# A chunked scan, its constant table and its convolution recast: chunk of 128 tokens, constants by TensorE, activations as the stationary operand

## The diff under test

The chunk of the scan becomes the whole group of 128 tokens. `states_of` has one state per group, two batches in the upper and two in the lower 64 partitions of one bank; VectorE multiplies this bank by `mixw` in PSUM and folds it into `ym` directly, so that `st`, the ScalarE copy of it and the old `ym` product are gone. The constant term is put by TensorE into the PSUM banks of `y_of` ahead of the carried part (`constants_of`), and `p_tab`, its four ScalarE copies and the 33 GpSimd adds are gone. The statistics use `bn_aggr` into PSUM instead of arithmetic on the parts of `bn_stats`; the first layer norm runs three steps ahead instead of two, and in place in `h`; the loops of the sweep are unrolled. The convolution has the activations (128 tokens x 64 group-batches of a channel) as stationary operand and a 128x128 matrix of taps, read reversed, as moving operand; ScalarE copies each bank to `yT`, TensorE transposes it, and VectorE adds it. The taps come from a table of 256 words a channel, read with one word's shift per partition, one slot of 8 channels per bank in a ring of 7 slots. The loads of the three gate tables are issued after the last transposes of the convolution.

```diff
-SLOT_CHANS = 16
-SLOTS = 2
+SLOT_CHANS = 8
+SLOTS = 7
+TURN_RING = 3
+TURN_LAG = 2
+AHEAD = 3
...
 SyncE
-            for q, t in ((GA, ga_t), (GB, gb_t), (GAB2, gab2_t)):
-                rows(q, t, gates_in)
...
+            sp.dma_start(kern_d.rearrange("(k p) d -> p k d", p=P), kpad[:, :, :]).then_inc(k_out, 16)
...
-                for half in range(2):
-                    src = toep_d[:, slot * SLOT_CHANS:(slot + 1) * SLOT_CHANS, :]
-                    sp.dma_start(toep[half * HALF:(half + 1) * HALF, ring, :, :], src).then_inc(toep_in[ring], 16)
+                src = bass.AP(tensor=kern_d.tensor, offset=slot * SLOT_CHANS * KROW,
+                              ap=[[1, P], [KROW, SLOT_CHANS], [1, P]])
+                sp.dma_start(toep[:, slot % SLOTS, :, :], src).then_inc(toep_in[slot % SLOTS], 16)
...
+            sp.wait_ge(turned_mm, CONV_BANKS)
+            for q, t in ((GA, ga_t), (GAB2, gab2_t), (GB, gb_t)):
+                rows(q, t, gates_in)
...
 GpSimd
-                    pool.tensor_tensor(z[:, 1 - par, :, :], z[:, 1 - par, :, :], a_t[:, :, :], ALU.mult).then_inc(za_done, 1)
+                    pool.tensor_tensor(group(h, k), group(h, k), a_t[:, :, :], ALU.mult).then_inc(za_done, 1)
...
-            pool.wait_ge(p_done, G // B)
-            for n in range(CONV_BANKS):
-                for part, gs in enumerate(by_parts(n)):
-                    hc = h[:, gs, :, conv_chans(n)]
-                    pc = p_tab[:, gs, conv_chans(n)].unsqueeze(2).to_broadcast([P, gs.stop - gs.start, B, BANK_CHANS])
-                    pool.wait_ge(conv_added, n + 1 + part)
-                    pool.tensor_tensor(hc, hc, pc, ALU.add).then_inc(p_added, 1)
             pool.wait_ge(gates_in, 48)
...
 ScalarE
-                act.copy(st[bot, par, :, :], z_bank(par)[bot, :, :]).then_inc(st_done, 1)
...
-                act.copy(p_tab[:, r * B:(r + 1) * B, :], by_batch((fo, f1)[r % 2])).then_inc(p_done, 1)
...
+            for n in range(CONV_BANKS):
+                act.wait_ge(conv_mm, n + 1)
+                if n >= TURN_RING:
+                    act.wait_ge(turned_mm, n + 1 - TURN_RING)
+                act.copy(yT[:, n % TURN_RING, :], conv_bank(n)).then_inc(conv_out, 1)
...
 VectorE
-                    aggregate(kinds(t), bn_both, parts_both, mv_both, ve_both, t + 3)
+                    v.wait_ge(bn_both, t + AHEAD + 1)
+                    for which in range(2)[kinds(t)]:
+                        for b in range(B):
+                            last = v.bn_aggr(mv_ps[:, which, b, :], bn[:, which, b, :])
+                    last.then_inc(mv_both, 1)
+                    v.wait_ge(mv_both, t + AHEAD + 1)
+                    v.tensor_scalar(ve[:, kinds(t), :], mv_ps[:, kinds(t), :, 1], EPS, None, ALU.add).then_inc(ve_both, 1)
...
-                    v.scalar_tensor_tensor(st[top, 1 - par, :, :], st[top, par, :, :], d_g[:, 0:1], z_bank(par)[top, :, :],
-                                           ALU.mult, ALU.add).then_inc(carried, 1)
+                    v.tensor_tensor(bank, bank, over_pair(mixw[:, :]), ALU.mult).then_inc(mixed, 1)
...
+                    v.scalar_tensor_tensor(ym[:, (k + 1) % 2, :, :], ym[:, k % 2, :, :], d_g[:, 0:1], bank,
+                                           ALU.mult, ALU.add).then_inc(carried, 1)
...
-                    v.scalar_tensor_tensor(nmr[:, par, kinds(t), :], mv[:, 0, kinds(t), :], -0.5, rstd[:, par, kinds(t), :],
-                                           ALU.mult, ALU.mult).then_inc(nmr_both, 1)
-                if live(t - 2):
-                    v.tensor_tensor(ym[:, par, :, :], st[:, par, :, :], over_batches(mixw[:, :]), ALU.mult) \
+                    v.scalar_tensor_tensor(nmr[:, par_of(t), kinds(t), :], mv_ps[:, kinds(t), :, 0], -1.0,
+                                           rstd[:, par_of(t), kinds(t), :], ALU.mult, ALU.mult).then_inc(nmr_both, 1)
...
 TensorE
+            def constants_of(k):
+                if k >= 2:
+                    pe.wait_ge(y_added, k - 1)
+                for b in range(B):
+                    last = pe.matmul(by_batch(y_banks(k))[:, b, :], f_all[0:HALF + 1, k, :], mixb[0:HALF + 1, :],
+                                     start=b % 2 == 0, stop=True, skip_group_check=True)
...
-                for b in range(B):
-                    last = mm(z_bank(par)[:, b, :], w_z[:, :], group(zh, k)[:, b, :], True, True)
+                for rows, bs in ((top, slice(0, PAIR)), (bot, slice(PAIR, B))):
+                    last = mm(z_bank(k)[rows, :], w_z[:, :], zh[:, k, bs, :].rearrange("p b c -> p (b c)"), True, True)
...
-                for b in range(B):
-                    last = mm(by_batch(f1)[:, b, :], e_y[:, :], ym[:, par, b, :], True, True)
+                pe.wait_ge(carried, k)
+                for i, rows in enumerate((top, bot)):
+                    last = pe.matmul(y_banks(k)[:, i, :], e_y[rows, :], ym[rows, k % 2, :, :].rearrange("p b c -> p (b c)"),
+                                     start=False, stop=True, skip_group_check=True)
...
-                    for half in (top, bot):
-                        last = mm(conv_bank(n)[half, col:col + TILES], toep[half, ring, place, :],
-                                  zh[half, :, :, c].rearrange("p g b -> p (g b)"), True, True)
+                for j in range(BANK_CHANS):
+                    half, pair = (top, bot)[j % 2], j // 2
+                    last = mm(conv_bank(n)[half, pair * P:(pair + 1) * P],
+                              zh[:, :, :, n * BANK_CHANS + j].rearrange("p g b -> p (g b)"),
+                              reversed_taps(toep[:, n % SLOTS, j, :]), True, True)
...
+            def turn(n):
+                pe.wait_ge(conv_out, n + 1)
+                if n >= TURN_RING:
+                    pe.wait_ge(conv_added, n + 1 - TURN_RING)
+                for pair in range(BANK_CHANS // 2):
+                    rows = slice(pair * P, (pair + 1) * P)
+                    last = pe.transpose(turned_bank(n)[:, rows], yT[:, n % TURN_RING, rows], ident[:, :])
+                last.then_inc(turned_mm, 1)
```

More of the change, by code:

```diff
@@ L51, in adaln_block @@
     CONV_BANKS = C // BANK_CHANS
+    PAIR = B // 2
+    KROW = 2 * P
     assert N == HALF and B * C == 2 * BANK and KB == 2 and G % 4 == 0 and 2 * HALF == P
@@ L65, in adaln_block @@
         h = tile(ctx, "h", [P, G, B, C])
-        p_tab = tile(ctx, "p_tab", [P, G, C])
+        turned = ExitStack()
+        yT = tile(turned, "yT", [P, TURN_RING, BANK])
+        w_raw = tile(turned, "w_raw", [P, 2, BANK])
+        turned.close()
         ga_t = tile(ctx, "ga_t", [P, B, C])
@@ L173, in adaln_block @@
         a_in, gates_in, mod_columns_in = sem("a_in"), sem("gates_in"), sem("mod_columns_in")
-        x_in = [sem("x_in0"), sem("x_in1")]
+        x_in = [sem(f"x_in{k}") for k in range(G)]
         toep_in = [sem(f"toep_in{s}") for s in range(SLOTS)]
@@ L232, in kinds @@
         def kinds(t):
-            return slice(0 if live(t + 2) else 1, 2 if live(t) else 1)
-        FIRST_STEPS = dict(first=2, last=G + 2, full_from=4, full_to=G - 3)
+            return slice(0 if live(t + AHEAD) else 1, 2 if live(t) else 1)
+        LAST_STATE = G - 2
         STEPS = dict(first=-1, last=G + 1, full_from=2, full_to=G - 3)
@@ L281, in zfT_block, with z_bank, y_banks, over_pair @@
             return fo[:, k, b * P:(b + 1) * P]
-        def z_bank(par):
-            return by_batch((acc, tr)[par])
+        def z_bank(k):
+            return acc[:, k % 2, :]
+        def y_banks(k):
+            return (tr, fo)[k % 2]
+        mv_ps = f1[:, 1, 0:4 * B].rearrange("p (w b s) -> p w b s", w=2, b=B)
+        def over_pair(t):
+            return t.unsqueeze(1).to_broadcast([P, PAIR, C])
         def over_batches(t):
@@ L316, in _, with load_x @@
         def _(sp):
[L317 to L322, removed]
+            def load_x(k):
+                sp.dma_start(group(h, k), dram_group(x_g, k)).then_inc(x_in[k], 16)
             with nc.allow_non_contiguous_dma(reason="columns of a few hundred words, once"):
@@ L362, in _ @@
             for k in range(4, 6):
-                load_x(k, k % 2)
+                load_x(k)
             sp.wait_ge(mod_rows, 1)
@@ L373, in _ @@
                         sp.dma_start(t[:, k, :], src).then_inc(mod_columns_in, 16)
[L375 to L384, removed]
-            sp.wait_ge(k_ready, 1)
[L386 to L390, removed]
-            def load_toep(slot):
-                ring = slot % SLOTS
-                for half in range(2):
-                    src = toep_d[:, slot * SLOT_CHANS:(slot + 1) * SLOT_CHANS, :]
-                    sp.dma_start(toep[half * HALF:(half + 1) * HALF, ring, :, :], src).then_inc(toep_in[ring], 16)
-            sp.wait_ge(k_out, 16 * KB)
-            sp.wait_ge(wf_split, 1)
-            sp.wait_ge(p_done, G // B)
+            for k in range(6, 10):
+                load_x(k)
+            sp.wait_ge(k_ready, 1)
```

(223 more changed lines are left out.)

111 lines of the change are left out of this document (41 added, 70 removed).

## What the kernel has to compute

```python
def _s4d(u, log_tau, log_dt, mix, D):
    B, C, T = u.shape
    tau = jax.nn.softplus(log_tau)
    dt = jax.nn.softplus(log_dt)
    t = jnp.arange(T, dtype=jnp.float32)
    E = jnp.exp(-(tau * dt)[:, None] * t[None, :])
    K = mix @ E                                   # C x T taps
    n = 2 * T
    Uf = jnp.fft.rfft(u, n=n, axis=-1)
    Kf = jnp.fft.rfft(K, n=n, axis=-1)
    y = jnp.fft.irfft(Uf * Kf[None], n=n, axis=-1)[..., :T]
    return y + D[None, :, None] * u
...
h = _layernorm(x, axis=-1) * (1 + ca) + sa
x = x + ga * _L0_attn_ref(h, ...)      # layernorm, _s4d, residual, layernorm, fc1, gelu, fc2
h = _layernorm(x, axis=-1) * (1 + cb) + sb
x = x + gb * _L0_ffn_ref(h, ...)
```

## Baseline

| what | value |
|---|---|
| median of three runs | 726.94 us (726.21 to 729.24) |
| span of the profiled execution | 726.1 us |
| setup, up to the first bn of the sweep's step 1 | 0 to about 44.6 us |
| sweep, then convolution, then main loop's first matmuls | to 191.7 us, to 261.2 us, from 272.4 us |
| VectorE busy in the 30 us from 110 to 140 us | 29.46 us |
| TensorE busy there, its granted clock | 19.16 us, 0.73 of full speed |
| GpSimd busy there | 20.91 us |
| TensorE in the 20 us from 220 to 240 us, its clock | 19.45 us, 1.00 |
| four banks of the convolution (chain of waits, at 213.97 us) | 3.75 us |
| four 128x128 transposes in the convolution (chain, at 217.72 us) | 0.59 us |
| TensorE, 128x256 matmul records of `zh,w_z`, mean; 128x512 of the fp32r `g_hi,fc_hi` | 443 ns; 404 ns |
| highest rate of all DMA in one of 40 slices | 253 GB/s |
| last add of the convolution to the first rstd of the main loop | 261.2 to 263.4 us |

### One profiled run, no edit

The page is one execution under the profiler, slowest core; times in us unless marked ns, Lnnn a source line. Parts: engine busy times, 40 slices in busy tenths (PEclk is TensorE's granted clock), DMA queues, the critical chain, the costliest instruction groups (busy, mean ns, idle before and its releaser), DMA issues.

```text
span 726.1 us, 12220 instructions
## 1 busy us (share of the span) xinstructions
PE 621.3 (86%) x4331; PEld 546.2 (75%) x4331; DVE 581.7 (80%) x1085; ACT 333.6 (46%) x618; POOL 309.1 (43%) x185
## 2 busy tenths in 40 slices
PE   4565555757799849999999999999999999999984
PEld 0453444545688848898998998999999999999973
DVE  3689999999534336789899899889889889889864
ACT  0746555556001023356456346346346446456423
POOL 3456666663245631125324334334334334334333
PEclk9567887687989968999999999999999999999996
DMA  7639930000356420001011011011011011012101
GB/s 214 178 92 248 253 76 0 0 0 0 79 143 161 130 74 1 1 1 59 6 53 58 16 42 58 20 38 58 24 34 58 27 31 58 29 30 59 31 28 59
DMA packets 58167, 45.81 MB, mean 63 GB/s; under 512 B 24205, under 2 KB 55570, under 8 KB 58138
## 3 DMA queue, kind: packets, MB, share of 16 engines
q1 hardware_dynamic: 56778, 45.41, 22.2%
q10 hardware_dynamic: 1360, 0.01, 0.1%
HBM read 32.79 MB, written 12.61 MB: 63 GB/s over the span
## 4 chain that ended last, share of the span: by engine, by line
PE 66%; DVE 18%; DMA 6%; issue 5%; POOL 2%; ACT 1%; DVEq 1%; SPq 1%; ACTq 0%; POOLq 0%
PE ps L1004 36%; PE ps L1151 25%; DVE bn L731 6%; PE ps L1129 4%; DMA toep<-toep_d 3%; DVE nmr L765 3%; DVE mv L721 2%; DMA h<-in_L_attn_x_dram 1%; DVE h L761 1%; DVE ym L771 1%; DMA mod_d<-modr 1%; POOL rstd L493 1%; DMA sa_t<-mod_d 1%; DVEq L731 1%; DVE mv L725 0%
## 5 line engine op out<-in xcount | busy, mean ns | idle before, releaser
L653 ACT ACTIVATE gel<-ps,fc1b_c 128x512 f32<-128x512 f32 x128 | 87.7, 686 | 194.9 <-PE ps L1004 127.0
L1151 PE MATMUL ps<-fc_hi,hid_hi 128*128 128x256 f32 x512 | 145.5, 284 | 0.2
L1151 PE MATMUL ps<-fc_lo,hid_hi 128*128 128x256 f32 x512 | 144.2, 282 | 0.0
L1151 PE MATMUL ps<-fc_hi,hid_lo 128*128 128x256 f32 x512 | 143.2, 280 | 0.0
L527 POOL TENSOR_TENSOR xr<-s,xr 128x1024 f32<-128x1024 f32 (+1 forms) x17 | 38.7, 2276 | 171.5 <-DVE s L948 171.5
L1004 PE MATMUL ps<-g_hi,fc_hi 128*128 128x512 f32 x256 | 103.3, 404 | 3.5 <-DVE g_lo L896 3.5
L920 DVE CAST hid_hi<-gel 128x512 fp32r<-128x512 f32 x128 | 81.8, 639 | 27.5 <-ACT gel L653 27.0
L1004 PE MATMUL ps<-g_hi,fc_lo 128*128 128x512 f32 x256 | 101.5, 396 | 0.0
L1004 PE MATMUL ps<-g_lo,fc_hi 128*128 128x512 f32 x256 | 101.4, 396 | 0.0
L1151 PEld LDWEIGHTS ps<-fc_hi,hid_hi 128*128 128x128 f32 x512 | 96.3, 188 | 4.6 <-DVE hid_lo L896 1.1
L1151 PEld LDWEIGHTS ps<-fc_lo,hid_hi 128*128 128x128 f32 x512 | 96.3, 188 | 3.4
(11 more groups left out here) (134 smaller groups left out, 1261.2 us busy)
## 6 DMA issues: line engine op xcount, KB each, us to landing
h<-in_L_attn_x_dram SPq DMA_DIRECT2D x16, 512.0 KB, 5.7
toep<-toep_d SPq DMA_DIRECT2D x32, 256.0 KB, 4.1
xr<-in_L_attn_x_dram SPq DMA_DIRECT2D x16, 512.0 KB, 4.4
out_dram<-tb SPq DMA_DIRECT2D x15, 512.0 KB, 3.2
toep_d<-kpad SPq DMA_DIRECT2D x2, 2048.0 KB, 12.2
w_raw<-in_L_attn_fc_w_dram SPq DMA_DIRECT2D x8, 256.0 KB, 4.1
wm<-in_L_wmod_dram SPq DMA_DIRECT2D x1, 1024.0 KB, 8.3
wm<-in_L_wmod_dram SPq DMA_DIRECT2D x1, 512.0 KB, 4.0
```

Of the source, the lines that this page charges most:

```text
L653: act.activation(gel[:, m % 2, :], f1[:, m % 2, :], ACT.Gelu, bias=fc1b_c[:, m:m + 1]).then_inc(gelu_done, 1)
L1151: last = pe.matmul(by_batch(acc)[:, b, :], g[:, ring, b * P:(b + 1) * P], w[:, m, :], start=m == 0 and n == 0 and b % 2 == 0, stop=m == MB ...
```

## A guess before measuring

VectorE was taken to bound the sweep, TensorE and slot reads alternately the convolution. Sweep steps -21, shorter tail -5, convolution +5 and late gate tables +5 sum to -16 us, so 711 us, range 692 to 730 us.

## Measured

New time over old: 1.0084, so slower.

The changed kernel takes 733.22 us (median of four runs, 733.12 to 734.91) against 727.34 us of the kernel before in the same comparison: a ratio of 1.0084, with a 95% interval of 1.006 to 1.0107. It is slower by about 6 us, where 711 us were forecast.

The account below looks back on a forecast made before the run.

Parts of the forecast that it names:

- its step loses 1.2 us by halved operands and more by nmr: Sweep: VectorE's state update and mixw product halve to 512 elements, nmr reads PSUM; 9.4 us a step becomes 7.9 us.
- stand just behind VectorE: Sweep: GpSimd's 7 us a step and TensorE's serial constants, states and y keep the gain from being much more.
- the sweep gains 21 us: Sweep: 1.5 us less a step over some 14 full steps, 21 us in all.
- its tail 5 us: End of the sweep: one state less and no copy give about 5 us more gain.
- The convolution gets 5 us longer: Convolution: gets no shorter; 74 us taken, against 69 us before, 5 us more.
- the forecast 1.6 to 2.5 us: Convolution: estimated TensorE time for a bank, eight float32 matmuls and four transposes, against 0.94 us before.
- the 253 GB/s taken as the highest: Convolution: best rate seen, at which 25 slots and 2 MB of weights after the preload need 60 us.
- The forecast total of 15 MB: Convolution: data read in shifted 512-byte pieces, taking 115 us if reads reach only about 130 GB/s.
- GpSimd's adds of constants were off the path: GpSimd's adds of constants, removed by the change, were taken as off the path.
- the late gate tables cost 5 us: Start of the main loop: 1.5 MB of gate tables stand before GpSimd's first rstd, 5 us lost.
- The prediction's way to the other side: Convolution: shifted 512-byte reads at about 130 GB/s lose 45 us, giving about 747 us; chance of slower 0.16.
- (-21 -5 +45 +5): Terms with slow tap reads: sweep steps -21, sweep tail -5, convolution +45, late gate tables +5 us.

## Looking back

### Why the prediction was wrong

The main cause of the outcome is the place of the constant term in the sweep. TensorE's constants matmuls stand between y and the states that the next step's product on VectorE waits for, and TensorE was granted 1.2 GHz in the whole sweep. A step became a ring of 0.71 + 0.76 us on VectorE and 2.08 + 3.71 + 1.93 us on TensorE, 9.28 us with its gaps, where VectorE had needed 9.33 us before. With the constants issued behind the states, and nothing else changed in the program, the kernel took 687.67 us instead of 733.22 us; the granted clock rose with it, to 0.77 and 0.66 in two stretches of 30 us.

- **VectorE sets the pace of the sweep, and its step loses 1.2 us by halved operands and more by nmr, 1.5 us in all.** Right, and more than forecast: VectorE's busy time fell from 29.46 to 20.42 us of 30, some 2.8 us a step.
- **TensorE's serial constants, states and y, and GpSimd, stand just behind VectorE, so a step comes to 7.9 us and the sweep gains 21 us, its tail 5 us.** This is the step that failed. TensorE's three pieces alone, 7.72 us at the lower clock, would have fitted into 7.9 us: where the constants stood behind the states and the clock was at 1.2 GHz, a step did take 7.63 us. But in the changed order these pieces do not run beside VectorE's work. VectorE's product and sum stand in the same ring, 1.47 us more, which with the gaps makes 9.28 us. The stretch of the sweep gained 1.5 us, not 26. GpSimd was taken rightly as a bound: once TensorE is out of the way it sets 6.35 us a step.
- **The clock was not spoken of.** It was 0.73 in the sweep before, with TensorE busy for 19.16 of 30 us, and 0.50 after, with 25.25 us. One extra matmul a step, in the gap in which TensorE waits for VectorE, brought it to 1.00 and the kernel, otherwise as changed, to 695.87 us. At the higher clock the ring is no longer the limit, so either remedy, the new order or the extra matmul, suffices, and the loss needed both the order and the clock. Why the extra matmul raised the clock stays open.
- **The convolution gets 5 us longer, 74 us.** The sign was wrong by a little: 67.9 us after 69.5. A bank takes TensorE 1.39 us and its transposes 0.59 us, inside the forecast 1.6 to 2.5 us, but the loads (taps in 512-byte pieces, with weights among them) moved 293 to 308 GB/s in 20 us stretches, not the 253 GB/s taken as the highest. TensorE, not the DMA, set this stage: it was busy for all of the 20 us. That the slots double was misread; a slot had 512 KB before too, for 16 channels, and it is the bytes per bank that double. The forecast total of 15 MB does not suffer by it.
- **GpSimd's adds of constants were off the path; the late gate tables cost 5 us.** Right: 7.4 us instead of 2.2 us from the convolution's last add to the main loop's first power -1/2 (rstd). Moving the wait for these tables to their first use brought the kernel to 728.98 us, level with the kernel before within 0.3%.
- **The setup was left out of the sum.** It became 4.4 us longer up to the sweep's step 2. A cast and a subtraction on VectorE, over 128x512 elements, that stretched from 0.42 and 0.69 us to 2.48 and 2.72 us beside GpSimd's modulations make 4.1 us; around them gains and losses of about 2 us each, nmr's among them, nearly cancel. That the two wait for GpSimd is read from the times at which they end; no run took it away.

The prediction's way to the other side, tap loads at about 130 GB/s, did not happen; by its own terms (-21 -5 +45 +5) it comes to 751 us, not to the 747 us given. The kernel became slower because the gain that should have paid for the tables and the setup did not come.

### What to carry to other kernels

When an engine that sets the pace is relieved, add up the ring that closes through the other engines, each piece at the lower clock that the profile has shown, before counting the relief as gain; busy shares do not show it, since here VectorE, TensorE and GpSimd were at 68, 84 and 65% and the step still took 9.28 us. Work that hangs on no result of the step belongs behind the piece that the next engine waits for. A wait for data belongs where the data are read, not at the head of a loop whose first operations do without them.

### What the runs showed of the hardware

- TensorE's granted clock was not always higher in a busier stretch. It was 0.73 at 64% busy before, 0.50 at 84% in the changed sweep, 0.50 over 18.55 us without a gap with the constants behind the states, and, with the extra matmul a step, 1.00 at 88% over 9 us and at 80% over 30 us. The Trainium skill, "TensorE: Matmul & The Clock Gate", section "Part 1: The HAM clock gate", says that a monitor switches the clock between 1.2 and 2.4 GHz by how busy the engine has recently been. The two levels agree with the trace (y takes 2.08 or 1.13 us); by busy time as the profile counts it, the order of these stretches does not agree.
- A VectorE operation over 8 elements took 1838 ns in the mean with both tensors in SBUF, and 160 ns with one of them in PSUM. In the timeline before, such an operation begins at 37.45 us and ends at 39.75 us, beside a GpSimd operation from 37.38 to 39.72 us. In the changed kernel it takes 0.16 us from 109.85 us on, inside a GpSimd operation from 108.34 to 110.69 us. The Trainium skill, "GPSIMD Engine Reference", section "1. Specifications", says that GpSimd shares its SBUF interfaces with VectorE and contends with VectorE instructions that have two SBUF inputs or run in a 2-port mode. The trace agrees for nmr and for the subtraction of wf_lo, which have two SBUF inputs. The cast of wf_hi has one and was held too, 2.48 us instead of 0.42 us; whether it ran in such a mode, no run here shows.
- Reads of 512-byte pieces, each partition's one word further than the last, reached 316 GB/s over 20 us in the kernel with the constants behind the states, with some loads of weights among them; the highest of the 40 slices of the kernel before was 253 GB/s.
